# Neighbour picks a quarter tile further ahead, and the weight splits moved from GpSimd to ScalarE and VectorE

**Trace summary.** How to read it: one execution, slowest core, us unless ns; L and a number is a source line. 1 busy time by engine, 2 the same in 40 slices (tenths; PEclk the granted TensorE clock), 3 DMA queues, 4 the chain that set the end, 5 groups by cost and what they waited for, 6 DMA issues and landing times.

```text
span 1193.1 us, 22042 instructions
## 1 busy us (share of the span) xinstructions
PE 1095.3 (92%) x8124; PEld 787.4 (66%) x8124; DVE 967.0 (81%) x1063; ACT 375.9 (32%) x439; POOL 404.9 (34%) x202
## 2 busy tenths in 40 slices
PE   5578898988989889989999999999999999999998
PEld 5576786877868665446656656656656656656677
DVE  8977787697876726999899899889889989989860
ACT  4401223122231222133233333333333333333364
POOL 3653022020120201044444344344334334334465
PEclk8698999999999999999999999999999999999999
DMA  8354444354443331200020020020020020010000
GB/s 291 88 94 107 124 114 117 107 124 125 109 121 89 91 104 36 88 27 27 18 80 26 18 79 26 18 79 26 18 79 26 18 79 26 18 62 26 1 36 18
DMA packets 115294, 82.34 MB, mean 69 GB/s; under 512 B 69616, under 2 KB 102512, under 8 KB 115248
## 3 DMA queue, kind: packets, MB, share of 16 engines
q1 hardware_dynamic: 77616, 51.00, 16.6%
q10 hardware_dynamic: 37104, 28.84, 7.5%
q0 software_dynamic: 528, 1.84, 0.5%
HBM read 52.30 MB, written 12.58 MB: 54 GB/s over the span
## 4 chain that ended last, share of the span: by engine, by line
PE 74%; DVE 11%; issue 9%; POOL 2%; DMA 2%; DVEq 1%; ACT 1%; ACTq 0%; POOLq 0%
PE ps L961 21%; PE ps L813 18%; PE ps L976 8%; PE ps L978 8%; PE ps L977 8%; PE ps L837 4%; PE ps L856 4%; DVE region L533 2%; PE ps L887 2%; PE ps L876 2%; DVE region L568 1%; DMA region<-in_adj 1%; DVE region L525 1%; DVE region L547 1%; POOL region L325 1%
## 5 line engine op out<-in xcount | busy, mean ns | idle before, releaser
L360 POOL TENSOR_TENSOR region<-region 128x1024 f16<-128x1024 f32 x128 | 292.1, 2285 | 433.2 <-ACT region L772 433.1
L976 PE MATMUL ps<-v_hi,region 128*128 (+1 forms) x1024 | 282.5, 276 | 17.2 <-DVE region L580 17.2
L813 PE MATMUL ps<-region 128*128 128x256 fp8e4 (+1 forms) x2304 | 247.1, 273 | 51.4 <-DMA region<-region 22.3
L978 PE MATMUL ps<-v_hi,region 128*128 (+1 forms) x1024 | 282.2, 276 | 0.0
L977 PE MATMUL ps<-v_lo,region 128*128 (+1 forms) x1024 | 281.5, 275 | 0.0
L961 PE MATMUL ps<-region,kT_hi 128*128 (+1 forms) x1024 | 265.6, 381 | 4.4 <-DVE region L533 4.4
L771 ACT ACTIVATE region<-region 128x1024 f16 (+1 forms) x128 | 135.2, 1056 | 425.8 <-DVE region L568 416.5
L813 PEld LDWEIGHTS ps<-region 128*128 128x128 f16 x2304 | 216.3, 103 | 80.2 <-issue 43.5
L547 DVE TENSOR_TENSOR region<-region 128x1024 f32<-128x1024 f32 x112 | 193.5, 1728 | 22.4 <-DVE region L533 20.0
L533 DVE SCALAR_TENSOR_TENSOR region<-region,ps 128x512 f32 (+2 forms) x256 | 165.3, 681 | 37.4 <-DVE region L525 23.7
L961 PEld LDWEIGHTS ps<-region,kT_hi 128*128 (+1 forms) x1024 | 99.9, 98 | 108.7 <-DVE region L533 6.2
(11 more groups left out here) (88 smaller groups left out, 807.5 us busy)
## 6 DMA issues: line engine op xcount, KB each, us to landing
region<-in_adj SPq DMA_DIRECT2D x32, 512.0 KB, 3.9
region<-in_adj ACTq DMA_DIRECT2D x64, 256.0 KB, 3.0
x_scratch<-region ACTq DMA_DIRECT2D x8, 512.0 KB, 2.6
q_scratch<-region ACTq DMA_DIRECT2D x8, 512.0 KB, 4.1
region<-q_scratch SPq DMA_DIRECT2D x8, 512.0 KB, 4.4
region<-x_scratch SPq DMA_DIRECT2D x8, 512.0 KB, 3.3
out<-region SPq DMA_DIRECT2D x8, 512.0 KB, 2.7
region<-in_x ACTq DMA_DIRECT2D x7, 512.0 KB, 3.3
```

The costliest lines, as they stand in the source:

```text
L360: nc.gpsimd.tensor_tensor(p_lo[:, slot], p_f[:, slot % 2], p_hi[:, slot], ALU.subtract).then_inc(p_ready, 1)
L813: nc.tensor.matmul(agg[par][:, d, cols], half[:, c * E + t, d * P:(d + 1) * P], picked8[:, par, 2 * c + t // 2, cols, t % 2], start=(c == ...
L976: nc.tensor.matmul(acc[:, e, 0:D + 1], hi, v_hi[:, tile, 0:D + 1], start=first, stop=False)
L978: last = nc.tensor.matmul(acc[:, e, 0:D + 1], lo, v_hi[:, tile, 0:D + 1], start=False, stop=final)
```

**Starting point.**

| | before |
|---|---|
| time, median of 3 | 1195.37 us (1195.32 to 1196.79) |
| profiled execution, time / span | 1194.97 / 1193.1 us |
| TensorE busy | 1095.3 us (92%) |
| VectorE busy | 967.0 us (81%) |
| GpSimd busy | 404.9 us (34%) |
| ScalarE busy | 375.9 us (32%) |
| TensorE idle before L813, "issue" | 19.1 us in 6 waits |

**Task.**

```python
h = jnp.maximum(_layernorm(x, axis=-1), 0.0)
_, idx = jax.lax.top_k(adj.astype(jnp.float32), 16)
hidden = h + jnp.sum(h[idx], axis=1) / 16
x = x + (jax.nn.relu(hidden @ W1 + b1) @ W2 + b2)
h = jnp.maximum(_layernorm(x, axis=-1), 0.0)
q, k, v = h @ Wq.T, h @ Wk.T, h @ Wv.T
scores = jnp.where(adj.T, q @ k.T, -1e30)
attn = jnp.where(adj.T, jax.nn.softmax(scores, axis=1), 0.0)
return x + attn @ v
```

**Modification.** VectorE no longer waits for the weight product after its 18th piece; it does six further pieces (until the second tile of block 1 is complete) instead of five, and two more in the loop of block 1, so that each later loop starts with a tile's third piece where it started with its fourth. ScalarE issues the five weight loads after its first two chunks of the layer norm, each to a place of its own, and copies the high halves after the last chunk. VectorE writes the low halves in block 1, and TensorE forms the weight product in block 1, behind `down`, in another PSUM bank.

```diff
-LEAD = 5
...
-        w_f = [act_h[0].rearrange("p a b -> p (a b)").bitcast(F32), act_h[1].rearrange("p a b -> p (a b)").bitcast(F32)]
+        w_f = [act_h[0].rearrange("p a b -> p (a b)").bitcast(F32).rearrange("p (c n) -> p c n", c=DC),
+               act_h[1].rearrange("p a b -> p (a b)").bitcast(F32).rearrange("p (c n) -> p c n", c=HC),
+               q_out[:, 0].rearrange("p a b -> p (a b)").bitcast(F32).rearrange("p (c n) -> p c n", c=DC),
+               q_out[:, 1].rearrange("p a b -> p (a b)").bitcast(F32).rearrange("p (c n) -> p c n", c=DC),
+               h2[:, 0:DC, :]]
+        w_split = (w1, w2, wq, wk, wv)
...
-        wqk_ps = pa[:, 0, :].rearrange("p (a n) -> p a n", a=DC)
+        wqk_ps = pa[:, 3, :].rearrange("p (a n) -> p a n", a=DC)
...
@@ GpSimd @@
-            def split_w(n):
-                src, w = staged(n), loads[n][1]
-                pool.wait_ge(w_loaded[n % 2], 16 * (n // 2 + 1))
-                order.mark(nc.gpsimd.tensor_copy(w[0], src))
-                order.wait()
-                nc.gpsimd.tensor_tensor(w[1], src, w[0], ALU.subtract).then_inc(w_split, 1)
...
             for c in range(NB):
                 split_h(c)
-                if c == 1:
-                    load_w(0)
-                    load_w(1)
-                for n in {5: (0,), 6: (1,), 7: (2, 3, 4)}.get(c, ()):
-                    split_w(n)
-                    if n + 2 < len(loads):
-                        pool.wait_ge(w_split, n + 1)
-                        load_w(n + 2)
...
             pool.wait_ge(b_loaded, 32)
+            pool.wait_ge(w_lo, 2)
@@ VectorE @@
-            weights_low()
-            at_piece = 18 + LEAD
+            def w_low(n):
+                dve.wait_ge(w_hi, n + 1)
+                nc.vector.tensor_tensor(w_split[n][1], w_f[n], w_split[n][0], ALU.subtract).then_inc(w_lo, 1)
+
+            at_piece = 24
             pieces(18, at_piece)
             for b in range(1, NB):
                 hid_low(b - 1)
+                if b == 1:
+                    w_low(0)
+                    w_low(1)
                 pieces(at_piece, at_piece + 1)
                 if b >= 2:
                     q_low(b - 2)
                 pieces(at_piece + 1, at_piece + 2)
                 if b >= 2:
                     v_low(b - 2)
+                else:
+                    w_low(2)
+                    w_low(3)
+                    w_low(4)
                 pieces(at_piece + 2, at_piece + 11)
                 add_residual(b - 1)
                 pieces(at_piece + 11, at_piece + 12)
                 scale_h(b - 1)
+                if b == 1:
+                    weights_low()
                 pieces(at_piece + 12, at_piece + 16)
                 h_low(b - 1)
                 at_piece += 16
+                if b == 1:
+                    pieces(at_piece, at_piece + 2)
+                    at_piece += 2
@@ ScalarE @@
+            def load_w(n, w):
+                act.dma_start(w_f[n], w.rearrange("(c p) n -> p c n", p=P)).then_inc(w_loaded[n], 16)
+
+            def w_high(n):
+                act.wait_ge(w_loaded[n], 16)
+                nc.scalar.copy(w_split[n][0], w_f[n]).then_inc(w_hi, 1)
+
+            def weights_high():
+                act.wait_ge(qk_w_done, 1)
+                nc.scalar.copy(wqk[0], wqk_ps).then_inc(qk_w_hi, 1)
+
+            ln0(0)
+            for n, w in enumerate((W1, W2, Wq, Wk, WvT)):
+                load_w(n, w)
+            for c in range(2, NB, 2):
                 ln0(c)
-            act.wait_ge(qk_w_done, 1)
-            nc.scalar.copy(wqk[0], wqk_ps).then_inc(qk_w_hi, 1)
+            for n in range(5):
+                w_high(n)
             act.wait_ge(b_loaded, 32)
             hid_high(0)
             for b in range(1, NB):
                 for c in range(HC):
                     relu(b - 1, c)
+                if b == 1:
+                    weights_high()
+                    act.wait_ge(w_lo, 5)
@@ TensorE @@
-            pe.wait_ge(w_split, 5)
-            weight_product()
             for c in range(NB):
                 sum_picks(0, c, 3, 1)
             add_self(0)
...
                 sum_run(b, 0, (0, 1))
                 if b == 1:
-                    pe.wait_ge(qk_w_lo, 1)
+                    pe.wait_ge(w_lo, 1)
                 up_all(b - 1)
                 sum_run(b, 0, (2, 3, 4, 5))
+                if b == 1:
+                    pe.wait_ge(w_lo, 4)
                 down(b - 1)
+                if b == 1:
+                    weight_product()
                 sum_run(b, 0, (6, 7))
                 sum_run(b, 2, (0, 1, 2, 3, 4, 5))
+                if b == 1:
+                    pe.wait_ge(qk_w_lo, 1)
                 turn_h2(b - 1)
                 sum_run(b, 2, (6, 7))
                 add_self(b)
+                if b == 1:
+                    pe.wait_ge(w_lo, 5)
                 project_q(b - 1)
```

More of the change, by code:

```diff
@@ L190, in two_layers @@
         x_loaded = [sem(f"x_loaded{i}") for i in range(NB)]
-        w_loaded = [sem(f"w_loaded{i}") for i in range(2)]
+        w_loaded = [sem(f"w_loaded{i}") for i in range(5)]
         b_loaded, xres_loaded, x1_stored, q_stored = sem("b_loaded"), sem("xres_loaded"), sem("x1_stored"), sem("q_stored")
         adj_in_loaded, q_loaded, x1_loaded, out_stored = sem("adj_in_loaded"), sem("q_loaded"), sem("x1_loaded"), sem("out_stored")
-        consts_ready, w_split, pool_order, dve_order = sem("consts_ready"), sem("w_split"), sem("pool_order"), sem("dve_order")
+        consts_ready, w_hi, w_lo = sem("consts_ready"), sem("w_hi"), sem("w_lo")
+        pool_order, dve_order = sem("pool_order"), sem("dve_order")
         dve_consts, place_ready = sem("dve_consts"), sem("place_ready")
@@ L722, in load_mask @@
                               adj_v[jb, :, :, bass.ts(i, BLK)]).then_inc(adj_in_loaded, 16)
-            for c in range(0, NB, 2):
+            def load_w(n, w):
[10 more added lines that the diff above has]
+            for c in range(2, NB, 2):
                 ln0(c)
-            act.wait_ge(qk_w_done, 1)
-            nc.scalar.copy(wqk[0], wqk_ps).then_inc(qk_w_hi, 1)
+            for n in range(5):
+                w_high(n)
             act.wait_ge(b_loaded, 32)
```

**Forecast.** The prediction took TensorE to bound the kernel where the change acts. Gains of 19 (holes), 5 (slow starts) and 12 us (entry into block 1) sum to 36, less 1: about 1160 us, range 1153 to 1174.

**Outcome.** Faster: a run takes 3.0% less time than it did.

The changed kernel takes 1159.39 us (median of 4, 1158.14 to 1164.53) against 1196.08 us of the kernel before, timed beside it: ratio 0.970, 95% interval 0.968 to 0.972. The prediction was 1160 us.

A forecast was written before the change was run, and what follows sets the result against it.

The forecast's parts named there:

- "issue" was a wait for data: Block starts: the 3.18 us hole without a releaser is TensorE waiting for the second tile's picks; six holes, 19.1 us.
- The rival, that TensorE was slow to issue: Block starts: holes are code issue and stay; with block 0 delayed by splits and load issues, about 1200 us; no separate chance.
- Six holes of 3.18 us and three slow starts of 1.67 us, 24.1 us: Block starts: earlier picks remove six holes, 19.1 us, and three slow starts (5.32 us against 3.65), 5.0 us.
- VectorE has room: First-layer blocks: VectorE, busy 81%, then has some 40 us of work in a block of 45.7, which fits.
- The weights' five low halves: Some 5 us on VectorE, during TensorE's 3.65 us of sums ahead of the up product; 0 to 2 us may show.
- The 1 us set aside for them: Deduction from the 36 us gain, for the weights' low halves on VectorE, of which 0 to 2 us may show.
- The entry into block 1, 12 us: Before block 1: 15.0 us of waits and slow start, less a 3 us wait left: 12 us gained.
- the wait ahead of the weight product: Before block 1: TensorE's 4.04 us wait for GpSimd's splits, counted in the 15.0 us there.
- the wait for picks (8.21 down to 3): Before block 1: TensorE's 8.21 us wait for transposed picks shrinks to 3 us, as VectorE still has six pieces to do.
- the slow start: Block 1's first sums took 6.41 us against 3.65; counted in the 15.0 us before block 1.
- the 5.01 us hold on the weight product: Before block 1: VectorE stands 5.01 us for the weight product, given as a reason the picks are late.
- the stretching of VectorE: Before block 1: VectorE is stretched while GpSimd splits, also making the picks late; no size of its own.

**Why the prediction was right.**

**Main cause: the picks of a block's second tile were written too late.** Picks are VectorE's marks of the neighbours of each node; SyncE's queue transposes them by DMA, and only then can TensorE sum the rows that they name. The time fell from 1196.08 to 1159.39 us, and in the traces 24.1 of the 36.7 us came from the starts of blocks 2 to 7. Before, VectorE wrote the second tile's picks behind hid_low, its step that writes the low halves of the sums just finished and so waits for their end. The transpose landed some 4.7 us after the picks (140.43 to 145.11), while TensorE stood for 3.18 us. Now the picks are written one piece earlier, ahead of the step h_low (L477 in the kernel before), where VectorE stood idle:

```profile
133.51 1.23 DVE L477 TENSOR_TENSOR kT_lo<-ps,kT_hi 128x1024 f16<-128x1024 f32 x1 [4.08 <-ACT kT_hi L685]
```

From block 3 on this gave TensorE full blocks of 45.52 us in place of 48.9 or 50.5. With VectorE's new order of pieces alone put into the old kernel it took 1170.18 us, 26 us less than the old kernel beside it (1196.39); with VectorE's old order alone put back into the changed kernel it took 1183.63 us, 24 us more. The new order also brings two further scans forward, in block 1; they do not carry the gain, since without them the changed kernel took 1160.27 us.

**"issue" was a wait for data: right.** The profile named no releaser for the 3.18 us. The prediction read the wait from other engines: SyncE issues the row load only once the transpose has landed, and TensorE started 0.07 us after that load (145.11, 145.18). With VectorE's old order put back into the changed kernel the pair is 132.97 and 133.05. The rival, that TensorE was slow to issue, fails: with nothing changed in the old kernel but VectorE's order, all six holes vanished.

**Six holes of 3.18 us and three slow starts of 1.67 us, 24.1 us: right.** All six holes went, and the slow starts with them. The stretch of blocks 2 to 7, in which five of the holes lay, lost 20.90 us in the traces; the first hole, ahead of block 2, is another 3.18: 24.08. One new wait of 0.63 us came in block 2, for v_lo (VectorE's low halves of the value projection), behind the two scans that now stand ahead of that block's hid_low; it is already in that sum.

**VectorE has room: right.** The prediction put 40 us of work into a block of 45.7 us; the trace shows 39.0 to 39.2 us in blocks 3 and 4, of 45.5. The weights' five low halves, forecast at some 5 us, took 2.35 + 1.86 us on VectorE in block 1. The 1 us set aside for them was not needed: no wait of TensorE for a weight shows.

**The entry into block 1, 12 us: near in sum, wrong in its parts.** The forecast was 4.04 us from the wait ahead of the weight product, 5.2 from the wait for picks (8.21 down to 3) and 2.76 from the slow start. TensorE's last sums of block 0, the adding of each node's own row behind them, and the first sums of block 1, first before, then after:

```profile
75.64 8.80 PE L813 MATMUL ps<-region 128*128 128x128 fp8e4 x128
84.28 1.07 PE L826 MATMUL ps<-ident,region 128*128 128x128 f16 x16
93.57 6.41 PE L813 MATMUL ps<-region 128*128 128x256 fp8e4 x32 [8.21 <-DMA region<-region]
```

```profile
65.65 7.31 PE L825 MATMUL ps<-region 128*128 128x128 fp8e4 x128 [0.84 <-DMA region<-region]
72.80 1.07 PE L838 MATMUL ps<-ident,region 128*128 128x128 f16 x16
80.26 5.17 PE L825 MATMUL ps<-region 128*128 128x256 fp8e4 x32 [6.39 <-DMA region<-region]
```

Block 0's work ends 11.48 us earlier (73.87 against 85.35). Of this some 5.8 us are its last picks, which landed earlier (by 71.42 before, 65.65 now); 4.2 us are the rest of the wait and the weight product, which no longer stand there (71.42 to 75.64); and 1.5 us are the clock (a mean granted clock of 0.82 in the last sums before, 1.00 now). The wait for picks fell by 1.82 us only, to 6.39 in place of 3, and the slow start by 1.24 us, to 5.17 in place of 3.65. Less the product, which takes its 1.5 us in block 1 now, that is some 13 us where 12 were forecast. That the sum came out was luck: the wait and the slow start gave some 5 us less than forecast, and the earlier end of block 0 some 6 us more.

**GpSimd's splits were worth more than the prediction gave them.** It named the 5.01 us hold on the weight product first and the stretching of VectorE second. With the splits alone put back on GpSimd, and no hold, the kernel took 1166.49 us against the 1159.39 of the changed one, 7 us more, and the picks of block 1's second tile came 9.9 us later. In all they came 14.4 us earlier than before the change (89.14 to 74.76). The other 4.5 us are the hold and the new order around hid_low; no run took these two apart.

The Trainium skill, page "SBUF — State Buffer", section "Who interferes with whom", says that a VectorE instruction with two SBUF inputs contends with a GpSimd instruction that reads SBUF, and that the port pair which the two share is an exclusive lock. The traces agree. In the kernel before, VectorE's 16-column operation, which takes 0.17 us alone, took 1.85 and ended at 50.66; GpSimd's split beside it ended at 50.63:

```profile
48.81 1.85 DVE L396 TENSOR_TENSOR region<-region 128x16 uint8<-128x16 uint8 x1
```

```profile
48.22 2.41 POOL L325 TENSOR_TENSOR region<-region 128x1024 f16<-128x1024 f32 x1
```

**What to carry to other kernels.**

When a profile gives idle time to "issue", look for a neighbour's event at the same instant: here the queue's next load, 0.07 us ahead of the matmul, gave the wait away. In a fixed order of instructions, the last step of what a later stage needs should not stand behind an operation that waits for the end of the present stage, if there is idle time ahead of it. An engine that is off the critical path can still be costly by stretching small operations on the engine that is on it; moving GpSimd's ten splitting operations to ScalarE and a less pressed stretch of VectorE was worth 7 us here.

**What the runs showed of the hardware.**

The same hole does not always cost the clock. Windows before, the hole and the 32 matmuls behind it at two block starts (length, TensorE busy, then weight loads, VectorE, ScalarE, GpSimd, granted clock, DMA share, GB/s):

```profile
142.00:145.18 3.18, 0.01 (x1) 0.03 (x1) 3.18 (x3) 1.01 (x1) 0.00 (x0) 1.00 1.09 257
145.18:148.67 3.49, 3.49 (x32) 3.12 (x33) 3.35 (x6) 0.00 (x0) 0.00 (x0) 1.00 0.64 197
190.87:194.05 3.18, 0.00 (x1) 0.03 (x1) 3.18 (x3) 1.01 (x1) 0.00 (x0) 1.00 1.08 251
194.05:199.21 5.16, 5.16 (x32) 3.92 (x33) 4.92 (x7) 0.00 (x0) 0.00 (x0) 0.67 0.45 140
```

After one hole of 3.18 us the clock stayed at the upper level, 2.4 GHz (1.00); after another it was at 1.2 GHz for part of the stretch (a mean of 0.67), and the same sums took 5.16 us. This befell 3 of 6 holes before the change and 4 of 6 with VectorE's old order put back into the changed kernel. With the holes gone, the windows of blocks 2 to 7 all show 1.00. The wait of 3.4 us that is left among the first scores shows the same: behind it the up product (the network's first) took 8.19 us in the changed kernel (a granted clock of 0.64) and 5.38 us (1.00), at a wait of 3.46, in the changed kernel without the two further scans in block 1. Some microseconds of difference between two profiled executions can thus be clock alone.

The Trainium skill, page "TensorE: Matmul & The Clock Gate", section "HAM oscillation — how this bites in real kernels", tells of a kernel in which the wait for data ahead of each tile made every single tile start at the lower clock. This trace agrees only in part: waits of 3.17 and 3.18 us were followed by the lower clock in 3 of 6 cases.
